# A fused attention block with an FP8-gated product: the groups of batches written out, and VectorE's work put in another order

## The chip, the cores and the metric

One core of one Trainium2 chip runs the whole program in one launch. The metric is the device time of one execution in microseconds (us). Beside it stands a profile: one execution taken by the hardware profiler, with its span, the busy time of every engine and the instructions in order of time. Engines are named PE (TensorE's matmuls), PEld (its weight loads), DVE (VectorE), ACT (ScalarE), POOL (GpSimd) and SP (SyncE, which here only issues DMAs).

## The reference, cut to what matters

The input x is 8 batches of 512 tokens of 512 floats. There are 16 heads of 128.

```python
xn = layernorm(x)                                # no scale, no offset
q, k, v = xn @ W_Q + b_Q, xn @ W_K + b_K, xn @ W_V + b_V     # per head
attn = softmax(causal(q @ k.T / sqrt(128)))
s = sum over heads of (attn @ v) @ W_O + b_O
x_scale = max|xn| / 358.4 ; w_scale = max(max|xn|, max|weight|) / 358.4
y = (fp8(xn / x_scale) * x_scale) @ (fp8(weight / w_scale) * w_scale).T
return x + s * silu(y + bias)
```

`fp8` rounds to the float8 e4m3 grid. All products of the attention are wanted in float32 precision.

## The kernel before, in words

Float32 products are made of three TensorE products each: every operand is split into a `_hi` part that TensorE reads at its fast rate and a rest `_lo` (the value less `_hi`), and `product` (L338) adds hi·hi, hi·lo and lo·hi in PSUM. ScalarE makes each `_hi` by a copy out of PSUM, VectorE each `_lo` by a subtraction, GpSimd the `_lo` of the weights.

**Order of work.** The 8 batches go in 4 groups of 2 (8 tiles of 128 tokens each), the 16 heads in 8 pairs. A *pair* n (0 to 31) is one group with one pair of heads; n divided by 8 is the group. A pair has four *units* k = 0 to 3: batch b = k // 2 of the group, head h = k % 2 of the pair. A unit makes its scores, its softmax and, one unit later, its weighted sum z. While it does so it also projects q and k of the next unit, half of the v of a later batch (`project_v`, L373: two tiles of tokens and both heads at a time) and, where z of both heads is there, the output projection of two tiles (`out_tiles` on TensorE, `add_tiles` on VectorE, which adds the product in `o_ps` to the sums `acc`).

Each engine has its own program, and the order within it is written by hand: the function `pair` stands once per engine, and semaphores tie the engines together. The pairs 0 to 3 are written out (`early=True`: statistics of the later batches, quantised weights), pairs 4 to 6 are a loop (`twice=True`: two tiles of the gate each), and then a loop over the groups holds pair 7 of its group (which brings in the tokens of the next group, `next_group`) and an inner loop over the seven pairs that follow. Pair 31 stands by itself. This is `over_pairs` (L189):

```python
with eng.Fori(0, GROUPS - 1) as group:
    pair(eng.snap(group * HP + (HP - 1)), next_group=eng.snap(group + 1))
    with eng.Fori(0, HP - 1) as m:
        pair(eng.snap(group * HP + HP + m))
pair(PAIRS - 1, last=True)
```

SyncE and GpSimd have like loops of their own.

**Probabilities are turned** for the product with v: VectorE transposes 32x32 blocks (`turn`, L1026), then SyncE writes them to memory and reads them back in the order wanted (L260, L264), ScalarE makes `pT_hi` (L612), VectorE `pT_lo` (`rest_turned`, L1017), and TensorE multiplies (`weigh_v`).

**The gate.** For each tile of tokens VectorE quantises in six steps (`quantise`, L974, L982 to L992: 0 to 3 scale and find the grid's step, 4 and 5 round and write `xq`). TensorE multiplies `xq` with the turned weights (`ffn`, L417), VectorE reads it (`ffn_half_y`), ScalarE takes tanh, VectorE makes `gate` (`ffn_gate`, L971). In an ordinary pair steps 0 to 3 stand in unit 2 ahead of the rest of V, steps 4 and 5 behind it, and TensorE's product stands right behind the scores of unit 3.

**A new group.** In pair 7 of a group the next group's tokens are normalised (`normalise`, L842; batch 0 in unit 0, batch 1 in unit 2) and, in units 1 and 3, turned on TensorE through `o_ps` (`front`, L350), split by ScalarE (`split_x`, L556) and VectorE (`rest_x`, L848). `o_ps` is also where the output projections land, so a `front` waits for `acc_done`, VectorE's `add_tiles` (L999). GpSimd finishes the old group's tiles meanwhile (`finish`, L727: product with the gate, sum with x, store).

On VectorE a unit runs: scores' masks and maxima (L1052), `rowinv`, `rest_turned`, rest of q, `turn`, `ffn_gate`, `add_tiles` (units 1 and 3), rest of k, (`rest_x`), rest of z, (`rest_x`), steps 0 to 3, rest of V, steps 4 and 5, (`normalise`), `add_tiles` (units 0 and 2).

Of the kernel before, what the change touches and what calls it, by code (L numbers as in the profile page):

```python
# [31 lines left out]
P = 128  # L32
BATCH, SEQ, D, HEADS, E = 8, 512, 512, 16, 128
KT = D // P
TT = SEQ // P
# [36 lines left out]
def attention_gated_ffn(nc, x, W_Q, W_K, W_V, W_O, b_Q, b_K, b_V, b_O, ffn_w, ffn_b, out):  # L72
# [9 lines left out]
    with ExitStack() as ctx:  # L82
# [132 lines left out]

        def group_count(n):

            return (n >> 3) * GT

        def ffn_tile(n, k, early, twice, last):  # L220

            if early:
                return 0 if n == FFN_PAIR and k == 2 else None
            if twice and k in (0, 2):
                return n * 2 + (k // 2 - 2 * FFN_PAIR - 1)
            return n if k == (0 if last else 2) else None
# [3 lines left out]
        def _(sp):  # L230
# [35 lines left out]
            def pair(n, early=False, next_group=None, last=False):  # L266
                coming = [held(sp, head(n + 1, h)) for h in range(2)]
                for k in range(4):
# [24 lines left out]
                    if next_group is not None and k == 3:  # L293
                        sp.wait_ge(x_turned, next_group * GT + GT)
                        for b in range(GB):
                            start = TILES - TT if isinstance(next_group, int) else sp.snap(next_group * GT + GT + b * TT)
                            if b == 1 or not isinstance(next_group, int):
                                load_x(b, start)
# [21 lines left out]
            with sp.Fori(0, GROUPS - 2) as group:  # L320
                pair(sp.snap(group * HP + (HP - 1)), next_group=sp.snap(group + 1))
                with sp.Fori(0, HP - 1) as m:
                    pair(sp.snap(group * HP + HP + m))
            pair(PAIRS - 1 - HP, next_group=GROUPS - 1)
            with sp.Fori(PAIRS - HP, PAIRS - 2) as n:
                pair(n)
# [10 lines left out]
        def _(pe):  # L337
# [23 lines left out]
            def project_v(b, half):  # L361

                for i in range(2):
                    at = b * SEQ + (2 * half + i) * P
# [93 lines left out]
            def pair(n, early=False, twice=False, next_group=None, last=False):  # L458
                first = early and n == 0
                for k in range(4):  # L460
# [8 lines left out]
                    tile = ffn_tile(n, k - 1, early, twice, last)  # L469
# [31 lines left out]
                    if more:  # L501
                        if tile is not None:
                            pe.wait_ge(half_y_done, tile + 1)
                        project_qk(1, nh, nb)
                    if next_group is not None and h == 1:
# [4 lines left out]
                    if not (first and k == 0):  # L510
                        owner, pb, ph = (n, (k - 1) // 2, (k - 1) % 2) if k > 0 else (n - 1, 1, 1)
                        weigh_v(u - 1, pb, ph, owner * 4 + 2 * pb + 2)
# [27 lines left out]
        def _(act):  # L540
# [24 lines left out]
            def split_v(b, half, count):  # L565
                act.wait_ge(v_made, count)
                if half == 1:
                    nc.scalar.activation(v_last[:, b, :], q_ps[:, 2 * E:4 * E], ACT.Copy)
                nc.scalar.activation(v_hi[:, b, 2 * half:2 * half + 2, :], q_ps[:].rearrange("p (t e) -> p t e", t=2),  # L569
# [51 lines left out]
            def pair(n, early=False, twice=False, next_group=None, last=False):  # L621
                first = early and n == 0
                for k in range(4):
# [12 lines left out]
                    tile = ffn_tile(n, k - 1, early, twice, last)  # L636
# [18 lines left out]
                    front = next_group is not None and h == 1  # L655
                    if front:
# [3 lines left out]
                    if not begin:  # L660
                        owner, pb, ph = (n, (k - 1) // 2, (k - 1) % 2) if k > 0 else (n - 1, 1, 1)
                        split_z(u - 1, head(owner, ph), pb, ph)
# [4 lines left out]
                    if front:  # L667
                        for t in range(2, TT):
                            split_x(b, t, next_group * GT + b * TT + t + 1)
# [7 lines left out]
                    if not (last and k >= 2):  # L677
                        split_v(1 if k < 2 else 0, h, n * 4 + 3 + k)
                    if k == 1 and not last:
# [16 lines left out]
        def _(pool):  # L696
# [81 lines left out]
            with pool.Fori(0, GROUPS - 1) as group:  # L778
                pair(pool.snap(group * HP + (HP - 1)), group=group)
                pair(pool.snap(group * HP + HP), done_group=group)  # L780
                with pool.Fori(1, HP - 1) as m:
                    pair(pool.snap(group * HP + HP + m))
# [6 lines left out]
        def _(dve):  # L789
# [66 lines left out]
            def rest_v(b, half, count):  # L856
                dve.wait_ge(v_hi_done, count)
                tiles = slice(2 * half, 2 * half + 2)
# [181 lines left out]
            def pair(n, early=False, twice=False, next_group=None, last=False):  # L1040
                first = early and n == 0
                for k in range(4):
# [3 lines left out]
                    quantised, gated = (ffn_tile(n, step, early, twice, last) for step in (k, k - 1))  # L1046
# [41 lines left out]
                    front = next_group is not None and h == 1  # L1088
                    if front:
                        for t in range(2):  # L1090
                            rest_x(b, t, next_group * GT + b * TT + t + 1)
# [3 lines left out]
                    if front:  # L1095
                        for t in range(2, TT):
                            rest_x(b, t, next_group * GT + b * TT + t + 1)
                    if quantised is not None:
                        quantise(quantised, range(0, 4))
                    if not (last and k >= 2):  # L1100
                        rest_v(1 if k < 2 else 0, h, n * 4 + 3 + k)
                    if quantised is not None:
                        quantise(quantised, range(4, 6))
                    if next_group is not None and h == 0:

                        dve.wait_ge(x_loaded[b], next_group * 16 + 16)
                        for t in range(TT):
                            normalise(b * TT + t, next_group * GT + b * TT + t)
                    if early:
# [48 lines left out]
```

## Time and profile before

| what | value |
|---|---|
| time, median of 3 runs | 2073.4 us (2070.44 to 2074.57) |
| the profiled execution, its time | 2071.78 us |
| its span, first to last instruction | 2070.2 us |
| PE busy | 1989.5 us, 96% |
| DVE busy | 1501.2 us, 73% |
| ACT busy | 1277.6 us, 62% |
| POOL busy | 454.8 us, 22% |

The profiled execution lies 1.6 us below the median of the runs, and 1.6 us of it lie around the span. Busy time of PE is the sum of its matmuls' durations; a wait of PE shows as idle time ahead of an instruction, in square brackets, with what released it.

### The profile page before, as it was taken

The numbers are of one execution on the slowest core, as the hardware profiler recorded it, in microseconds if no ns is written. First come the engines' busy times: TensorE is split into PE (matmuls) and PEld (weight loads), VectorE is DVE, ScalarE is ACT, GpSimd is POOL, SyncE is SP. The second block draws the span as 40 slices with busy tenths as digits, with TensorE's granted clock in tenths as the row PEclk, the third lists the DMA queues.
The fourth block names the chain that finished last, engine by engine and source line by source line (L and its number), as shares of the span: only waits on it lengthen the run. The fifth ranks groups of instructions, "written<-read, shape, count | busy, mean of one in ns | idle before, by whom it ended". The sixth has DMA issues, their size and how long they took to land.

```text
span 2070.2 us, 36354 instructions
## 1 busy us (share of the span) xinstructions
PE 1989.5 (96%) x10831; PEld 1709.1 (83%) x10831; DVE 1501.2 (73%) x3395; ACT 1277.6 (62%) x2976; POOL 454.8 (22%) x281
## 2 busy tenths in 40 slices
PE   7999999999899999999899999999899999999997
PEld 6788788888788888888778888888788888888886
DVE  7777877777777766776767777667676777776686
ACT  3776656567565666665556656666565566566663
POOL 2111111111541111111153111111125211111113
PEclk9999999999999999999999999999999999999998
DMA  5554454343754434444365444344335544443433
GB/s 166 161 160 125 122 158 118 111 127 98 214 146 116 119 115 123 129 129 117 90 198 143 122 114 119 116 122 129 105 111 167 153 121 123 114 118 117 122 106 102
DMA packets 214971, 267.35 MB, mean 129 GB/s; under 512 B 14544, under 2 KB 177920, under 8 KB 214912
## 3 DMA queue, kind: packets, MB, share of 16 engines
q1 hardware_dynamic: 210432, 252.00, 42.9%
q0 software_dynamic: 4480, 14.68, 2.1%
q8 instruction: 22, 0.36, 0.1%
q14 instruction: 37, 0.30, 0.1%
HBM read 175.01 MB, written 91.62 MB: 129 GB/s over the span
## 4 chain that ended last, share of the span: by engine, by line
PE 75%; DVE 13%; issue 5%; ACT 5%; DMA 1%; DVEq 0%; SPq 0%; ACTq 0%
PE q_ps L340 10%; PE q_ps L342 9%; PE q_ps L341 9%; PE k_ps L340 5%; PE k_ps L341 5%; PE k_ps L342 5%; PE o_ps L340 4%; PE o_ps L342 4%; PE o_ps L341 4%; DVE quant_v L984 3%; PE z_ps L340 3%; PE z_ps L342 3%; PE z_ps L341 3%; PE scores_ps L340 2%; PE scores_ps L342 2%
## 5 line engine op out<-in xcount | busy, mean ns | idle before, releaser
L630 ACT ACTIVATE probs<-probs,least 128x128 f32<-128x128 f32 (+3 forms) x512 | 282.3, 553 | 358.8 <-DVE least L1052 357.3
L340 PE MATMUL q_ps<-wv_hi,xT_hi 128*128 128x256 f32 x1024 | 300.6, 294 | 2.1 <-DVE q_lo L853 1.6
L342 PE MATMUL q_ps<-wv_hi,xT_lo 128*128 128x256 f32 x1024 | 290.0, 283 | 0.0
L341 PE MATMUL q_ps<-wv_lo,xT_hi 128*128 128x256 f32 x1024 | 289.9, 283 | 0.0
L708 POOL TENSOR_TENSOR wqk_lo<-raw_qk,wqk_hi 128x1024 fp32r<-128x1024 f32 x64 | 170.0, 2656 | 534.3 <-ACT wqk_hi L543 534.3
L708 POOL TENSOR_TENSOR wo_lo<-raw_qk,wo_hi 128x1024 fp32r<-128x1024 f32 x32 | 78.2, 2445 | 928.2 <-ACT wo_hi L551 928.2
L1017 DVE TENSOR_TENSOR pT_lo<-turned,pT_hi 128x512 fp32r<-128x512 f32 x254 | 200.5, 822 | 72.1 <-ACT pT_hi L612 72.1
L646 ACT ACTIVATE probs<-probs,rowinv 128x128 f32<-128x128 f32 (+3 forms) x512 | 245.0, 555 | 0.0
L1052 DVE CUSTOM_DVE_ANT_0 probs<-scores_ps,mask 128x128 f32<-128x128 f32 (+3 forms) x512 | 222.0, 486 | 17.5 <-issue 14.4
L1037 DVE STREAM_TRANSPOSE turned<-probs 128x128 f32<-128x128 f32 x762 | 233.6, 367 | 0.0
L340 PE MATMUL q_ps<-xT_hi,wqk_hi 128*128 128x512 f32 x512 | 215.4, 421 | 4.2 <-DVE v_lo L859 4.2
L859 DVE TENSOR_TENSOR v_lo<-q_ps,v_hi 128x512 fp32r<-128x512 f32 x128 | 88.2, 689 | 172.2 <-ACT v_hi L569 171.7
L340 PE MATMUL o_ps<-wo_hi,z_hi 128*128 128x512 f32 x512 | 204.5, 399 | 6.1 <-DVE z_lo L1023 3.2
L342 PE MATMUL o_ps<-wo_hi,z_lo 128*128 128x512 f32 x512 | 203.5, 397 | 0.0
L341 PE MATMUL o_ps<-wo_lo,z_hi 128*128 128x512 f32 x512 | 202.7, 396 | 0.0
L342 PE MATMUL q_ps<-xT_hi,wqk_lo 128*128 128x512 f32 x512 | 202.6, 396 | 0.0
L341 PE MATMUL q_ps<-xT_lo,wqk_hi 128*128 128x512 f32 x512 | 201.7, 394 | 0.0
L340 PE MATMUL k_ps<-xT_hi,wqk_hi 128*128 128x512 f32 x512 | 199.7, 390 | 0.0
L341 PE MATMUL k_ps<-xT_lo,wqk_hi 128*128 128x512 f32 x512 | 199.4, 390 | 0.0
L340 PEld LDWEIGHTS q_ps<-wv_hi,xT_hi 128*128 128x128 f32 x1024 | 197.1, 192 | 2.6 <-issue 1.8
L342 PE MATMUL k_ps<-xT_hi,wqk_lo 128*128 128x512 f32 x512 | 199.2, 389 | 0.0
L341 PEld LDWEIGHTS q_ps<-wv_lo,xT_hi 128*128 128x128 f32 x1024 | 197.0, 192 | 0.0
(128 smaller groups left out, 4599.3 us busy)
## 6 DMA issues: line engine op xcount, KB each, us to landing
turned_rows<-turned SPq DMA_DIRECT2D x127, 640.0 KB, 3.0
turned<-turned_rows SPq DMA_DIRECT2D x508, 160.0 KB, 3.4
raw_qk<-in_L_attn_W_Q_dram SPq DMA_DIRECT2D x64, 256.0 KB, 3.9
raw_qk<-in_L_attn_W_K_dram SPq DMA_DIRECT2D x64, 256.0 KB, 4.3
raw_v<-in_L_attn_W_V_dram SPq DMA_DIRECT2D x32, 512.0 KB, 5.1
raw_qk<-in_L_attn_W_O_dram SPq DMA_DIRECT2D x32, 512.0 KB, 4.9
xn<-in_L_attn_x_dram SPq DMA_DIRECT2D x8, 1024.0 KB, 9.6
xres<-in_L_attn_x_dram POOLq DMA_DIRECT2D x28, 256.0 KB, 3.6
```

The lines of the kernel that those rows point to most:

```text
L340: nc.tensor.matmul(ps, left_hi, right_hi, start=first, stop=False, skip_group_check=True)
L341: nc.tensor.matmul(ps, left_hi, right_lo, start=False, stop=False, skip_group_check=True)
L342: return nc.tensor.matmul(ps, left_lo, right_hi, start=False, stop=last, skip_group_check=True)
L630: e = nc.scalar.activation(probs[:, cols], probs[:, cols], ACT.Exp, bias=least[:, i:i + 1], scale=-1.0, accum_out=rowsum[:, i:i + 1])
L646: nc.scalar.activation(probs[:, cols], probs[:, cols], ACT.Copy, scale=rowinv[:, i:i + 1]).then_inc(scaled, 1)
L708: nc.gpsimd.tensor_tensor(lo, raw, hi.bitcast(F32), ALU.subtract).then_inc(done, 1)
L859: nc.vector.tensor_tensor(v_lo[:, b, tiles, :], q_ps[:].rearrange("p (t e) -> p t e", t=2), v_hi[:, b, tiles, :].bitcast(F32), ALU.subtrac ...
L984: ins = nc.vector.tensor_scalar(quant_v[:], quant_v[:], inv_xw[:, 0:1], None, ALU.mult)
L1017: nc.vector.tensor_tensor(pT_lo[:, :, c0 * B:c1 * B], turned[:, :, c0:c1, :].rearrange("p a x c -> p a (x c)"), pT_hi[:, :, c0 * B:c1 * B] ...
L1037: ins = nc.vector.transpose(block, keys)
L1052: nc.vector.tensor_tensor_reduce(probs[:, cols], scores_ps[:, S_AT[i]:S_AT[i] + (i + 1) * P], mask[:, (TT - 1 - i) * P:], -SCALE, BIG, ALU ...
```

## The change

The loop over groups is written out in Python on each engine; within each group the inner loop over seven pairs stays a loop. Quantising moves in ordinary pairs from unit 2 to unit 0 (steps 0 to 3, behind the rest of z) and unit 1 (steps 4 and 5, ahead of the rest of k); in pairs 0 to 6 and in the last it stays in its place. TensorE's product of the gate does not move. V's halves swap: the first half is now tiles 2 and 3, the second tiles 0 and 1, so `v_last` (a copy of tile 3) is written in units 0 and 2 in place of 1 and 3. In units 1 and 3 of a pair with a new group, VectorE adds the sums ahead of `turn`, and the new tokens go behind z (tiles 0 and 1) and behind V (tiles 2 and 3) on TensorE, ScalarE and VectorE; batch 1 is normalised in unit 2 ahead of the rest of V.

```diff
@@ over_pairs (SyncE and GpSimd alike) @@
-            with eng.Fori(0, GROUPS - 1) as group:
-                pair(eng.snap(group * HP + (HP - 1)), next_group=eng.snap(group + 1))
-                with eng.Fori(0, HP - 1) as m:
-                    pair(eng.snap(group * HP + HP + m))
+            for group in range(GROUPS - 1):
+                start = (group + 1) * HP
+                pair(start - 1, next_group=group + 1)
+                with eng.Fori(start, start + HP - 1) as n:
+                    pair(n)
+        def v_tiles(half):
+            return slice(2, TT) if half == 0 else slice(0, 2)
...
+        def quantise_steps(n, k, place, early, twice, last):
+            if early or twice or last:
+                tile = ffn_tile(n, k + 1, early, twice, last)
+                return None if tile is None else (tile, {"after z": range(0, 4), "after v": range(4, 6)}.get(place, ()))
+            steps = {(0, "after z"): range(0, 4), (1, "before k"): range(4, 6)}
+            return (n, steps[k, place]) if (k, place) in steps else None
@@ TensorE, pair @@
-                    if next_group is not None and h == 1:
-                        base = next_group * GT + b * TT
-                        pe.wait_ge(acc_done, n * 8 + 2 * k - 2)
-                        for t in range(2):
-                            front(b, t, base + t + 1)
                     if not (first and k == 0):
                         ...
                         weigh_v(u - 1, pb, ph, owner * 4 + 2 * pb + 2)
                     if next_group is not None and h == 1:
-                        for t in range(2, TT):
+                        base = next_group * GT + b * TT
+                        pe.wait_ge(acc_done, n * 8 + 2 * k - 2)
+                        for t in range(2):
                             front(b, t, base + t + 1)
                     ...
                         project_v(1 if k < 2 else 0, h)
+                    if next_group is not None and h == 1:
+                        for t in range(2, TT):
+                            front(b, t, base + t + 1)
@@ ScalarE: split_x 0, 1 behind split_z; split_x 2, 3 behind split_v; v_last where half == 0 @@
...
@@ VectorE, pair @@
-                    if more:
-                        turn(u)
-                    if gated is not None:
-                        ffn_gate(gated)
...
-                    if h == 1 and not first or k == 3:
+                    front = next_group is not None and h == 1
+                    if front:
                         add_tiles()
+                    if more:
+                        turn(u)
+                    if gated is not None:
+                        ffn_gate(gated)
+                    if (h == 1 and not first or k == 3) and not front:
+                        add_tiles()
+                    quantise_part("before k")
                     if more:
                         rest_qk(1, u + 1, next_head)
...
                         rest_z(u - 1, head(owner, ph), pb, ph)
                     if front:
-                        for t in range(2, TT):
+                        for t in range(2):
                             rest_x(b, t, next_group * GT + b * TT + t + 1)
...
+                    if next_group is not None and k == 2:
+                        normalise_batch()
+                    quantise_part("after z")
                     if not (last and k >= 2):
                         rest_v(1 if k < 2 else 0, h, n * 4 + 3 + k)
+                    if front:
+                        for t in range(2, TT):
+                            rest_x(b, t, next_group * GT + b * TT + t + 1)
+                    quantise_part("after v")
+                    if next_group is not None and k == 0:
+                        normalise_batch()
```

## Rows read from the trace of the kernel before

**Rows 1.** The page, busy time of each engine, share of the span, instructions.

```profile
PE 1989.5 (96%) x10831; PEld 1709.1 (83%) x10831; DVE 1501.2 (73%) x3395; ACT 1277.6 (62%) x2976; POOL 454.8 (22%) x281
```

**Rows 2.** Waits of PE, whole span: for whom, us in total, times, longest.

```profile
PE z_ps L340 <- DVE pT_lo L1017: 17.0, 5, 6.7
PE o_ps L350 <- DVE acc L999: 15.5, 3, 5.2
PE k_ps L417 <- DVE xq L992: 13.8, 28, 1.9
```

**Rows 3.** Timeline, PE: start, duration, instruction, times, idle before and releaser.

```profile
461.86 1.04 PE L417 MATMUL k_ps<-ffn_wT,xq 128*128 128x512 bf16 x4 [0.37 <-DVE xq L992]
...
524.60 1.04 PE L417 MATMUL k_ps<-ffn_wT,xq 128*128 128x512 bf16 x4 [0.17 <-DVE xq L992]
...
539.16 1.96 PE L350 MATMUL o_ps<-ident,xn 128*128 128x128 f32 x8 [5.24 <-DVE acc L999]
...
555.01 0.40 PE L340 MATMUL z_ps<-pT_hi,v_hi 128*128 128x512 f32 x1
...
556.74 0.36 PE L340 MATMUL q_ps<-wv_hi,xT_hi 128*128 128x256 f32 x1
...
585.13 0.50 PE L340 MATMUL z_ps<-pT_hi,v_hi 128*128 128x512 f32 x1 [0.25 <-DVE pT_lo L1017]
...
596.57 1.04 PE L417 MATMUL k_ps<-ffn_wT,xq 128*128 128x512 bf16 x4 [1.88 <-DVE xq L992]
...
961.69 1.04 PE L417 MATMUL k_ps<-ffn_wT,xq 128*128 128x512 bf16 x4 [0.37 <-DVE xq L992]
...
989.87 0.76 PE L340 MATMUL z_ps<-pT_hi,v_hi 128*128 128x512 f32 x1 [6.71 <-DVE pT_lo L1017]
...
1033.18 1.04 PE L417 MATMUL k_ps<-ffn_wT,xq 128*128 128x512 bf16 x4 [0.17 <-DVE xq L992]
...
1104.78 1.04 PE L417 MATMUL k_ps<-ffn_wT,xq 128*128 128x512 bf16 x4 [1.74 <-DVE xq L992]
...
1469.88 1.04 PE L417 MATMUL k_ps<-ffn_wT,xq 128*128 128x512 bf16 x4 [0.37 <-DVE xq L992]
...
1541.28 1.04 PE L417 MATMUL k_ps<-ffn_wT,xq 128*128 128x512 bf16 x4 [0.17 <-DVE xq L992]
...
1613.11 1.04 PE L417 MATMUL k_ps<-ffn_wT,xq 128*128 128x512 bf16 x4 [1.74 <-DVE xq L992]
```

**Rows 4.** Windows: busy us (x instructions) of each engine; PEclk, DMA share, GB/s.

```profile
530.00:545.00 15.00, 9.77 (x48) 8.43 (x47) 10.57 (x17) 8.48 (x19) 10.96 (x11) 0.77 0.48 142
```

**Rows 5.** Chain that ended last, 975 to 990: start, us, what.

```profile
976.97 4.15 issue
...
981.30 3.49 issue
```

**Rows 6.** DMA queues, 970 to 990: packets, MB, share of 16 engines.

```profile
q14 instruction: 4, 0.03, 0.4%
```

**Rows 7.** DMA queues, 620 to 960: the only queue with packets.

```profile
q1 hardware_dynamic: 33584, 40.54, 42.3%
```

**Rows 8.** Timeline, DVE, units 2 and 3 of pair 7, unit 0 of pair 8.

```profile
519.19 2.51 DVE L984 TENSOR_SCALAR quant_v<-quant_v,inv_xw 128x512 f32<-128x512 f32 x1
...
524.47 1.91 DVE L842 TENSOR_SCALAR xn<-xn,mv,rstd 128x512 f32<-128x512 f32 x4
...
530.87 4.01 DVE L1017 TENSOR_TENSOR pT_lo<-turned,pT_hi 128x512 fp32r<-128x512 f32 x2 [0.55 <-ACT pT_hi L612]
...
535.47 1.79 DVE L1037 STREAM_TRANSPOSE turned<-probs 128x128 f32<-128x128 f32 x6
...
537.76 1.27 DVE L999 TENSOR_TENSOR acc<-o_ps,acc 128x512 f32<-128x512 f32 x2
...
560.53 0.69 DVE L859 TENSOR_TENSOR v_lo<-q_ps,v_hi 128x512 fp32r<-128x512 f32 x1 [1.44 <-ACT v_hi L569]
```

**Rows 9.** Timeline, POOL, unit 2 of pair 7.

```profile
518.80 2.62 POOL L708 TENSOR_TENSOR wqk_lo<-raw_qk,wqk_hi 128x1024 fp32r<-128x1024 f32 x1 [6.75 <-ACT wqk_hi L543]
```

More of the change, by code:

```diff
@@ L222, in ffn_tile @@
             if early:
[L223 to L226, printed above, removed]
+                return 0 if n == FFN_PAIR and k == 3 else None
+            if twice:
+                return n * 2 + (k // 2 - 2 * FFN_PAIR - 1) if k in (1, 3) else None
+            return n if k == (1 if last else 3) else None
+        def quantise_steps(n, k, place, early, twice, last):
[4 more added lines that the diff above has]
+            return (n, steps[k, place]) if (k, place) in steps else None
         @block.sync
@@ L319, in _ @@
                 pair(n)
[L320 to L326, printed above, removed]
+            for group in range(GROUPS - 1):
+                start = (group + 1) * HP
+                pair(start - 1, next_group=group + 1)
+                with sp.Fori(start, start + HP - (1 if group < GROUPS - 2 else 2)) as n:
+                    pair(n)
             pair(PAIRS - 2)
@@ L468, in pair @@
                         turn_ffn_weight()
-                    tile = ffn_tile(n, k - 1, early, twice, last)
+                    tile = ffn_tile(n, k, early, twice, last)
                     if tile is not None:
@@ L504, in pair @@
                         project_qk(1, nh, nb)
+                    if not (first and k == 0):
+                        owner, pb, ph = (n, (k - 1) // 2, (k - 1) % 2) if k > 0 else (n - 1, 1, 1)
+                        weigh_v(u - 1, pb, ph, owner * 4 + 2 * pb + 2)
                     if next_group is not None and h == 1:
@@ L635, in pair @@
                         split_turned(u - 1)
-                    tile = ffn_tile(n, k - 1, early, twice, last)
+                    tile = ffn_tile(n, k, early, twice, last)
                     if tile is not None:
@@ L655, in pair @@
                     front = next_group is not None and h == 1
+                    if not begin:
+                        owner, pb, ph = (n, (k - 1) // 2, (k - 1) % 2) if k > 0 else (n - 1, 1, 1)
+                        split_z(u - 1, head(owner, ph), pb, ph)
                     if front:
@@ L777, in _ @@
                 pair(n)
[L778 to L782, printed above, removed]
+            for group in range(GROUPS - 1):
+                start = (group + 1) * HP
+                pair(start - 1, group=group)
+                pair(start, done_group=group)
+                with pool.Fori(start + 1, start + HP - 1) as n:
+                    pair(n)
             pair(PAIRS - 1, last=True, group=GROUPS - 1)
@@ L1045, in pair, with quantise_part @@
                     begin = first and k == 0
-                    quantised, gated = (ffn_tile(n, step, early, twice, last) for step in (k, k - 1))
+                    gated = ffn_tile(n, k, early, twice, last)
+                    def quantise_part(place):
+                        part = quantise_steps(n, k, place, early, twice, last)
+                        if part is not None:
+                            quantise(*part)
                     for i in range(TT):
@@ L1095, in pair, with normalise_batch @@
                     if front:
-                        for t in range(2, TT):
+                        for t in range(2):
                             rest_x(b, t, next_group * GT + b * TT + t + 1)
[L1098 to L1104, printed above, removed]
+                    def normalise_batch():
                         dve.wait_ge(x_loaded[b], next_group * 16 + 16)
@@ L1108, in pair @@
                             normalise(b * TT + t, next_group * GT + b * TT + t)
+                    if next_group is not None and k == 2:
+                        normalise_batch()
+                    quantise_part("after z")
+                    if not (last and k >= 2):
+                        rest_v(1 if k < 2 else 0, h, n * 4 + 3 + k)
+                    if front:
+                        for t in range(2, TT):
+                            rest_x(b, t, next_group * GT + b * TT + t + 1)
+                    quantise_part("after v")
+                    if next_group is not None and k == 0:
+                        normalise_batch()
                     if early:
```

27 lines of the change are left out of this document (9 added, 18 removed).

## The prediction, made before the changed kernel was run

> **What bounds the kernel now.** I read the page first: PE is busy for 1989.5 us of the span, the next engine for 1501.2 [rows 1]. So PE sets the time, and a change can only win what PE waits or make PE wait anew. The 80.7 us in which PE is idle (2070.2 less 1989.5) are the whole prize. The list of waits then says for whom it waits: z for `pT_lo`, the new tokens for `acc`, the gate's product for `xq` [rows 2]; the rest are waits in the prologue and in the last pair, which the change leaves as they are. The timeline of PE says where: one wait for `acc` in unit 3 of each pair with a new group (5.24 us at 539.16, two more alike), one large wait for `pT_lo` where the loop over groups begins again (6.71 us at 989.87, and again one group later), and a small wait for `xq` in every ordinary pair, 0.37 us, which is 0.17 where a new group comes in and 1.7 to 1.9 in the pair after it [rows 3].
>
> A wait costs more than its own length, as PE comes out of it slowly: the granted clock was 0.77 in the 15 us around the wait at 539.16 [rows 4], so part of them ran at the lower of its two levels, 1.2 GHz. I therefore price the large waits by intervals between two products of the gate, which stand at the same place of every pair. From pair 6 to pair 7 it is 524.60 - 461.86 = 62.74 us: new tokens come in (unit 1) and nothing large waits. That is the clean interval with new tokens.
>
> **The loop written out.** From pair 14 to 15 the interval is 1033.18 - 961.69 = 71.49 us, from 22 to 23 it is 1541.28 - 1469.88 = 71.40 [rows 3]. The same work took 62.74, so the jump back costs 8.75 + 8.66 = 17.4 us. The chain there shows VectorE with nothing to wait for and still not starting: 4.15 and 3.49 us of "issue" [rows 5], and in those 20 us four packets on the queue that carries instructions [rows 6]. I read this as code being fetched again behind a far jump. The inner loops' jumps back cost nothing: from 620 to 960, where pairs go round the inner loop, no instruction packet moves at all [rows 7]. Written out, there is no far jump. The new code is read straight on, as in pairs 7 and 8 today, where PE shows no such wait. I take all of 17.4 off. The bounds: 17.4, and less if falling out of an inner loop costs a fetch (rival 2).
>
> The Trainium skill (Runtime: NRT & Kernel Launch, Instruction fetch mechanics) says that fetching ahead is sequential and that a taken branch to code outside a small window stalls until it is fetched. The trace agrees, with 7.64 us at this jump.
>
> **The new group's tokens, unit 3.** From pair 7 to 8, 15 to 16 and 23 to 24 the intervals are 71.97, 71.60 and 71.83 us [rows 3]; the same kind of pair without the waits is 62.74, so 9.23 + 8.86 + 9.09 = 27.2 us are at stake. This holds the wait for `acc`, its slow clock, and the longer wait for `xq` behind it. Does it go? On VectorE, `acc` is late for two reasons. First, unit 2 runs over: quantising starts with an instruction of 2.51 us and ends when normalising begins at 524.47 [rows 8]. Second, in unit 3 `turn` (from 535.47) and the gate stand ahead of the sums (from 537.76), which end at 537.76 + 1.27 = 539.03. The change takes 537.76 - 535.47 = 2.3 us away directly. In unit 2 quantising goes, but normalising takes its place, beside GpSimd's `wqk_lo` (518.80 to 521.42, [rows 9]). The instruction of 2.51 us started at 519.19 and ended at 521.70, just behind it; four of the same kind took 1.91 at 524.47, or 0.48 each, where GpSimd was idle. So I let normalising be held until 521.5, need some 1.5 us more, then the rest of V (0.69) and two sums (1.27): 525.0, where the sums of unit 2 end today at 524.47 + 1.91 + 1.27 = 527.6. That is 2.6 us earlier, and `acc` of unit 3 is there at 539.03 - 2.6 - 2.3 = 534.1. TensorE is done with k at 539.16 - 5.24 = 533.92, and z now goes first: 556.74 - 555.01 = 1.73 us elsewhere, so the sums are wanted at 535.65. They come 1.5 us early. The two `rest_turned` of 4.01 us keep their place ahead of them; z wants the second at 533.92, and it ends 2.6 us ahead of 530.87 + 4.01 = 534.88, at 532.3. Tiles 2 and 3 follow V, behind which their `xT_lo` is long made.
>
> What is late next: `turn` now stands behind the sums, so blocks come back closer to the next unit's z. In the one such case in the trace z waited 0.25 us (585.13). I allow 0.7 us in each group, 2.0 in all; the bounds are 0 and the 9 us of today. The unit 1 case has no wait today, and its sums go ahead of `turn` as well: 1.27 us later, and again z of the next unit may want it, at no more than the same price. It is inside the 2.0.
>
> The Trainium skill (SBUF — State Buffer, Who interferes with whom) says that VectorE in a two-port mode and GpSimd shut each other out for a whole instruction. The trace agrees at 521.42 and 521.70, and the rule speaks against normalising in unit 2; rival 1 is what it would do if I have its price too low.
>
> **Quantising in units 0 and 1.** 18 ordinary pairs (9 to 14, 17 to 22, 25 to 30) lose a wait of 0.37: 6.7 us. Six pairs with or right behind a new group still have 0.17 in the clean interval: 1.0 us. The wait goes for certain, as `xq` is now made some two units ahead of the product. What pays? In unit 0 the four steps are one of 0.69 and three of about 0.48 (nearest rows: the rest of V and normalising, [rows 8]), 2.1 us, ahead of the rest of V, which today waits 1.44 us for ScalarE at 560.53. So V's rest comes 0.7 us later, still ahead of the next q, which starts a whole scores' time behind it. Steps 4 and 5 add 1.4 us in unit 1, where the output projection stands between q and k on TensorE. GpSimd's weights' rests fall in units 1, 2 and 3, so in unit 0 the 2.51 should shrink to about 0.5. I price this at nothing; bounds: 0 to 2.1 us in each of 24 pairs (rival 4).
>
> **V's halves.** The same instructions; `v_last` moves from units 1 and 3 to 0 and 2, where ScalarE has less behind it. Early waits may move by a few tenths each way. Nothing.
>
> **The sum.** 17.4 + 27.2 + 6.7 + 1.0 = 52.3 us off, 2.0 on: 50.3 of the profiled execution's 2071.78, so 2021.5. The median of the runs lies 1.6 above that execution; I say 2022.
>
> **Rivals.**
>
> 1. *The new tokens still wait.* Normalising is held longer than I say, or the blocks come back late, and unit 3 (or the next z) waits 2 to 4 us in each group, with its slow clock half as much again: 3 to 6 us more, three times, 9 to 18 us. Time 2031 to 2040. For it: VectorE has little slack there, and GpSimd's `finish` is in the same stretch. Against: 1.5 us of cover by the rows. Chance 0.19.
>
> 2. *Falling out of a loop costs a fetch.* There are three exits of inner loops; each at up to 8.7 us gives 17 to 26 us back: 2039 to 2048. For it: VectorE's two pieces of issue could in part belong to the code behind the inner loop. Against: the exit of the loop over pairs 4 to 6 lies in the clean interval, and shows nothing. Chance 0.13.
>
> 3. *The inner loops fetch at every turn*, which ends on the other side. The place of each loop's code changes, and if an engine's body no longer fits where code is held, all 18 jumps back cost what the far one does: 18 x 8.7 = 157 us on, 107 net, 2178. From six such turns on the gain is gone (50.3 / 8.7). Against: two inner loops lie at two places today, and neither fetches. Chance 0.05.
>
> 4. *The quantising only moves its wait.* If the 2.1 us of unit 0 reach PE in all 24 pairs, 50 us come back and nothing changes: 2072. Against: 1.44 us of them lie in a wait, and PE has other work. Chance 0.03.
>
> **How the numbers follow.** As forecast: chance 0.60, with its own range of 2016 to 2030 (all waits gone and nothing new: 2071.8 - 53 = 2019, less a few for what small waits elsewhere give). The range from 2016 to 2042 takes in rival 1 and the lower half of rival 2, and leaves out rivals 3 and 4 and the upper half of 2. What a measurement here can tell from no change is 0.2%, 4 us: faster 0.60 + 0.19 + 0.13 = 0.92, same 0.03, slower 0.05.
>
> **What would show it.** Right: PE waits for `acc` L999 and for `xq` drop to what the first seven pairs leave (0.17 + 3 x 0.37 = 1.3 us for `xq`), the issue pieces on VectorE are gone, the multiplication by the scale takes 0.5 us in 24 pairs, pair 7 to 8 takes some 63 us. Wrong: instruction packets in the inner loops; issue on VectorE at 14 to 15; waits of PE for `v_lo` or `k_lo` in units 1 and 2; waits for `xT_lo` or `pT_lo` where the new group begins.

## The result, and the profile after

The changed kernel takes 2014.2 us (median of 4 runs, 2011.6 to 2015.1) where the kernel before took 2071.9 beside it (median of 4, 2069.7 to 2074.6): a ratio of 0.9719, 95% interval 0.9702 to 0.9736. The forecast was 2022 with a range of 2016 to 2042: the direction and the larger part of the 58 us were foreseen, but the measured time lies 7.8 us below the forecast and 1.8 below the range. The profiled execution of the changed kernel took 2014.6 us, its span is 2012.6 us and its mean granted clock 0.991 (0.984 before).

The page, busy time of each engine, answering to [rows 1]:

```profile
PE 1963.0 (98%) x10799; PEld 1707.4 (85%) x10831; DVE 1464.8 (73%) x3395; ACT 1283.4 (64%) x2976; POOL 446.9 (22%) x281
```

PE's idle time fell from 80.7 to 49.6 us (2012.6 less 1963.0), and as 32 records of PE are missing (10831 less 10799, of some 0.23 us each), to about 42. That is some 38 of the 57.6 us by which the span shrank. The other 19 are busy time that became shorter: part of it is clock, another part will turn out to be waits that this column counts as PE's work.

The list of waits of the changed kernel, PE and its weight loads (us in total, times, longest), answering to [rows 2]:

```profile
PE o_ps L362 <- DVE xT_lo L861: 7.1, 2, 3.7
...
PE z_ps L352 <- DVE pT_lo L1030: 6.3, 4, 2.6
...
PEld q_ps L352 <- DVE v_lo L872: 5.4, 3, 2.9
...
PEld k_ps L429 <- DVE xq L1005: 3.0, 4, 0.8
...
PE k_ps L429 <- DVE xq L1005: 2.2, 4, 0.6
...
PE scores_ps L384 <- DVE k_lo L866: 2.1, 2, 1.7
```

The new tokens' wait for `acc`, 15.5 us before, is gone from the list. New in it are waits for `k_lo` behind a new group and for `xT_lo` at one (3.43 of the 7.1 us; the other 3.7 lie in the prologue). The two rows of PEld are those to remember.

The timeline of PE in the changed kernel, products of the gate (with one missing record in each, hence x3) and the waits at the new groups, answering to [rows 3]:

```profile
461.39 0.81 PE L429 MATMUL k_ps<-ffn_wT,xq 128*128 128x512 bf16 x3 [0.60 <-DVE xq L1005]
...
523.11 0.81 PE L429 MATMUL k_ps<-ffn_wT,xq 128*128 128x512 bf16 x3
...
569.88 0.49 PE L384 MATMUL scores_ps<-k_first,q_first 128*128 128x128 f32 x2 [1.69 <-DVE k_lo L866]
...
578.33 0.50 PE L352 MATMUL z_ps<-pT_hi,v_hi 128*128 128x512 f32 x1 [0.93 <-DVE pT_lo L1030]
...
587.96 0.81 PE L429 MATMUL k_ps<-ffn_wT,xq 128*128 128x512 bf16 x3
...
947.80 0.81 PE L429 MATMUL k_ps<-ffn_wT,xq 128*128 128x512 bf16 x3
...
1009.51 0.81 PE L429 MATMUL k_ps<-ffn_wT,xq 128*128 128x512 bf16 x3
...
1033.86 0.48 PE L352 MATMUL z_ps<-pT_hi,v_hi 128*128 128x512 f32 x1 [1.54 <-DVE pT_lo L1030]
...
1073.63 0.81 PE L429 MATMUL k_ps<-ffn_wT,xq 128*128 128x512 bf16 x3
...
1495.21 0.81 PE L429 MATMUL k_ps<-ffn_wT,xq 128*128 128x512 bf16 x3
...
1513.30 1.94 PE L362 MATMUL o_ps<-ident,xn 128*128 128x128 f32 x8 [3.43 <-DVE xT_lo L861]
...
1562.34 0.81 PE L429 MATMUL k_ps<-ffn_wT,xq 128*128 128x512 bf16 x3
```

Pair 14 to 15, where the loop jumped back, now takes 1009.51 - 947.80 = 61.71 us (71.49 before), as much as pair 6 to 7 (523.11 - 461.39 = 61.72). The pairs with the tokens, 7 to 8, 15 to 16 and 23 to 24, take 64.85, 64.12 and 67.13 (71.97, 71.60, 71.83 before).

To see where the time came from I divided the two timelines of PE into units, from the start of one unit's scores to the start of the next, and took after less before, in sums over the profile:

| units | count | before, mean us | after, mean us | sum of the change, us |
|---|---|---|---|---|
| ordinary pairs, units 0 and 2 | 36 | 14.95, 14.94 | 14.77, 14.78 | -6.2 |
| all other units 0 and 2, without the kinds below | 22 | | | -3.5 |
| ordinary pairs, unit 3 | 18 | 16.19 | 15.65 | -9.6 |
| new group, unit 0 (the far jump) | 3 | 20.73 | 14.79 | -17.8 |
| new group, units 1 and 3 | 6 | 16.88, 25.11 | 16.51, 18.88 | -19.8 |
| pair behind, unit 3 | 3 | 17.60 | 15.65 | -5.9 |
| pair behind, units 0 and 1 | 6 | 14.96, 14.77 | 15.61, 15.57 | +4.3 |

All units together give -58.5. The prologue took 1.9 us more (first scores at 39.59 rather than 37.71), but over the executions below it lies anywhere from 37.5 to 39.8, whatever the kernel, so the change has no part in it that could be told.

The first two lines of the table are what the prediction had no term for: 9.7 us in units in which it expected nothing. Nearly all of it is the difference between 14.94 and 14.77, some 0.17 us in a unit, and the list of PE's waits in the kernel before had no row that would pay it. The list of the waits of PE's *weight loads* had. These two rows of the kernel before stand in the same view as [rows 2]:

```profile
PEld k_ps L417 <- DVE xq L992: 26.0, 28, 2.3
...
PEld q_ps L340 <- DVE v_lo L859: 23.0, 60, 2.9
```

So 60 times the weight load of q waited for the rest of V. One such place in the kernel before, the start of unit 0 of pair 9 (timeline; ScalarE, VectorE, weight load and matmul):

```profile
610.62 0.38 ACT L568 ACTIVATE v_last<-q_ps 128x256 f32<-128x256 f32 x1 [2.10 <-PE q_ps L342]
610.90 0.59 ACT L569 ACTIVATE v_hi<-q_ps 128x512 fp32r<-128x512 f32 x1
...
611.52 0.69 DVE L859 TENSOR_TENSOR v_lo<-q_ps,v_hi 128x512 fp32r<-128x512 f32 x1 [2.22 <-ACT v_hi L569]
...
612.00 0.39 PE L342 MATMUL scores_ps<-k_hi,q_lo 128*128 128x512 f32 x1
...
612.27 0.19 PEld L340 LDWEIGHTS q_ps<-xT_hi,wqk_hi 128*128 128x128 f32 x1 [0.31 <-DVE v_lo L859]
612.27 0.50 PE L340 MATMUL q_ps<-xT_hi,wqk_hi 128*128 128x512 f32 x1
...
612.84 0.40 PE L342 MATMUL q_ps<-xT_hi,wqk_lo 128*128 128x512 f32 x1
```

And the same place in the changed kernel:

```profile
601.78 0.60 ACT L581 ACTIVATE v_hi<-q_ps 128x512 fp32r<-128x512 f32 x1 [2.09 <-PE q_ps L354]
...
602.41 0.69 DVE L872 TENSOR_TENSOR v_lo<-q_ps,v_hi 128x512 fp32r<-128x512 f32 x1 [1.94 <-ACT v_hi L581]
...
603.17 0.19 PEld L352 LDWEIGHTS q_ps<-xT_hi,wqk_hi 128*128 128x128 f32 x1
...
603.17 0.39 PE L354 MATMUL scores_ps<-k_hi,q_lo 128*128 128x512 f32 x1
603.39 0.39 PE L352 MATMUL q_ps<-xT_hi,wqk_hi 128*128 128x512 f32 x1
...
603.86 0.39 PE L354 MATMUL q_ps<-xT_hi,wqk_lo 128*128 128x512 f32 x1
```

V and q share `q_ps`, so q must wait until VectorE has read V out of it. Before, ScalarE made the copy `v_last` ahead of `v_hi`: 0.28 us from start to start. VectorE's `v_lo` then ended at 612.21, and the weight load of q, which otherwise runs beside the product ahead of it (603.17 in the second fence), came behind it, at 612.27. PE shows no idle time for this; its product of 612.27 only reads 0.50 rather than 0.39. But from the last product of the scores to the third of q it is 612.84 - 612.00 = 0.84 us rather than 603.86 - 603.17 = 0.69. A matmul's listed length hides such a delay: the product of 612.00 is listed to 612.39, though in a row the next one starts 0.22 us behind it (603.17 and 603.39), so a delay of up to 0.17 us shows as busy time. With the halves swapped, no copy stands ahead of `v_hi` in units 1 and 3, and `v_lo` is there before q is wanted. In units 0 and 2, where the copy stands now, it costs nothing, as the output projection lies between V and the next q: in unit 0 of pair 9 the copy starts at 613.75, `v_lo` ends at 615.56, and q starts at 618.15.

The Trainium skill (TensorE: Matmul & The Clock Gate, Step-by-step: what each phase is for) says that the next tile's weights are loaded while the present matmul runs. The trace agrees: the load at 603.17 starts with the product of 603.17, whereas the late one starts 0.27 us behind the start of the product ahead of it (612.27 and 612.00).

### The profile page after: what moved, and what is told of

Its sections match the earlier page's. It is cut to its first block, busy times and chain, and to the rows that moved or that the text cites. A ratio compares the mean times of both kernels' runs of the same rounds, so it can differ in the third digit from the quotient of the medians.

```text
span 2012.6 us, 35714 instructions
## 1 busy us (share of the span) xinstructions
PE 1963.0 (98%) x10799; PEld 1707.4 (85%) x10831; DVE 1464.8 (73%) x3395; ACT 1283.4 (64%) x2976; POOL 446.9 (22%) x281
## 4 chain that ended last, share of the span: by engine, by line
PE 86%; DVE 6%; ACT 3%; DMA 2%; issue 2%; SPq 0%; DVEq 0%; ACTq 0%
PE q_ps L352 11%; PE q_ps L353 11%; PE q_ps L354 11%; PE o_ps L352 5%; PE o_ps L354 5%; PE o_ps L353 5%; PE k_ps L352 5%; PE k_ps L353 5%; PE k_ps L354 5%; PE z_ps L352 3%; PE z_ps L354 3%; PE z_ps L353 3%; PE scores_ps L352 3%; PE scores_ps L353 3%; PE scores_ps L354 3%
## 5 line engine op out<-in xcount | busy, mean ns | idle before, releaser
L720 POOL TENSOR_TENSOR wqk_lo<-raw_qk,wqk_hi 128x1024 fp32r<-128x1024 f32 x64 | 162.5, 2539 | 499.7 <-ACT wqk_hi L555 499.7
L352 PE MATMUL q_ps<-xT_hi,wqk_hi 128*128 128x512 f32 x512 | 208.2, 407 | 3.9 <-DVE v_lo L872 3.9
```

The costliest lines, as they stand in the source:

```text
L352: nc.tensor.matmul(ps, left_hi, right_hi, start=first, stop=False, skip_group_check=True)
L720: nc.gpsimd.tensor_tensor(lo, raw, hi.bitcast(F32), ALU.subtract).then_inc(done, 1)
```

## The experiments

**The swap taken back out of the changed kernel.** One theory was that the copy ahead of `v_hi` pays the 9.7 us, the rival that they come from the other edits.

```diff
 def v_tiles(half):
-    return slice(2, TT) if half == 0 else slice(0, 2)
+    return slice(0, 2) if half == 0 else slice(2, TT)
@@ split_v @@
-    if half == 0:
+    if half == 1:
         nc.scalar.activation(v_last...)
```

> The changed kernel with V's halves in the old order: the first half is tiles 0 and 1, and the copy v_last is made in units 1 and 3 again. Theory A (the copy): in units 1 and 3 the copy stands ahead of v_hi, V's rest comes later by it, and the first weights of the next unit's q wait. The units 0 and 2, which took 14.94 us before and 14.78 after in ordinary pairs, go back to 14.94, about 0.165 us in each of 64 units, 10.6 us in all: some 2025 us. Theory B (something else in the change made units 0 and 2 shorter, such as the moved quantising or the loop written out): the time stays at 2014, and units 0 and 2 at 14.78.

It took 2022.8 us, ratio 0.9761 (0.9747 to 0.9775), 8.5 above the changed kernel. In ordinary pairs units 0 and 2 are back at 14.94 and 14.96. The row of weight loads is back as well:

```profile
PEld q_ps L352 <- DVE v_lo L872: 20.2, 51, 2.9
```

So the swap pays it, and the rival falls. The swap moves the copy and the order of V's tiles together; the third run takes them apart.

**The swap alone, in the kernel before.** The same edit the other way round.

> The kernel before with V's halves swapped and nothing else. Theory A: 64 units at 0.165 us, 10.6 us less: 2061 us. Theory B: no change, 2072.

2061.7 us, ratio 0.9944 (0.9930 to 0.9957): 11.6 us faster by this edit alone. Units 0 and 2 of ordinary pairs take 14.77. The two weight load rows, of which only the second fell:

```profile
PEld k_ps L417 <- DVE xq L992: 25.9, 28, 2.2
PEld q_ps L340 <- DVE v_lo L859: 5.6, 3, 2.9
```

**A copy put back ahead of `v_hi`, halves left swapped.** The swap moves two things: the copy, and the order in which V's tiles are made. This separates them.

```diff
     if half == 0:
         nc.scalar.activation(v_last...)
+    else:
+        nc.scalar.activation(pT_last, q_ps[:, 0:P], ACT.Copy)   # 128x128, read by nobody
     nc.scalar.activation(v_hi...)
```

> The changed kernel with one copy of 128x128 more on ScalarE, from q_ps into pT_last (which is written anew before it is read), ahead of v_hi in units 1 and 3; the halves stay swapped. Theory A (the copy's time ahead of v_hi costs): the copy takes some 0.2 to 0.25 us from start to start, of which about 0.12 was free, so 0.1 to 0.13 us in each of 64 units come back, 6 to 8 us: 2020 to 2022 us. Theory C (it is the order of the tiles, not the copy): the time stays at 2014.

The time, 2016.8 us at 0.9723 (0.9706 to 0.9740), can't be told from the changed kernel's. The units can: 14.84 and 14.83 in place of 14.77 and 14.78, 0.06 to 0.07 back, with 50 waits of the weight load (15.1 us in all, 20.2 with the whole swap undone). That is half the dose expected, and the time of 2020 to 2022 that was expected with it did not come. The copy shows why: it delays `v_hi` by 0.17 us, not by the 0.28 of the larger one.

```profile
598.13 0.28 ACT L582 ACTIVATE pT_last<-q_ps 128x128 f32<-128x128 f32 x1 [2.10 <-PE q_ps L354]
598.30 0.59 ACT L583 ACTIVATE v_hi<-q_ps 128x512 fp32r<-128x512 f32 x1
```

So it is the copy. An estimate from these figures: a delay of 0.28 us costs 0.17 in a unit and one of 0.17 costs 0.06, so in both some 0.11 us are free, and the length of the copy alone gives both. That leaves nothing for the order of the tiles.

**Groups written out alone, in the kernel before.** Only `over_pairs` and its counterparts on SyncE and GpSimd.

> The kernel before with the loop over groups written out on all engines and nothing else. By the prediction: two jumps back at 8.7 us, 17.4 us less, 2054.5 us; the two waits of 6.7 and 6.2 us of z for pT_lo are gone and no instruction packets appear in the inner loops. Rival (leaving an inner loop costs a fetch): part of it stays, and VectorE shows issue at the start of pairs 15 and 23: 2058 to 2065.

2051.0 us, ratio 0.9893 (0.9878 to 0.9908): 22 us faster, 19 to 25 by the interval, against 17.4 expected. At its own place the number is as expected: unit 0 of the three new groups lost 17.3 us together, and both waits for `pT_lo` at the jump are gone. The remaining 5 us lie where the edit changed nothing that I can name (2.6 in unit 3 of the new groups, 2.8 in unit 2 of the first four pairs, where another execution below differs by 1.5 as well). They stay unexplained.

**Quantising moved alone, in the kernel before.** Only `ffn_tile`, `quantise_steps` and the three places on VectorE.

> The kernel before with quantising moved to units 0 and 1 of the ordinary pairs and nothing else. By the prediction: 0.37 us in unit 3 of 18 ordinary pairs, 1.9 us in each pair behind a new group: 12 to 13 us, and in unit 3 of a pair with a new group VectorE comes some 4 us earlier, so that the wait for acc falls from 5.2 to about 1 us: 17 us with the slow clock; about 2043. Theory D (the weight load's wait counts too): unit 3 of an ordinary pair shrinks by 0.53 us, from 16.19 to 15.65, and not by the 0.37 that the matmul's idle time shows: 3 us more, about 2040.

2041.5 us, ratio 0.9850 (0.9836 to 0.9863): 31 us faster, where the prediction's term for quantising was 7.7 (what it takes off at a new group stood in the term for the tokens). The time lies between the two forecasts, 2040 and 2043; the units tell them apart. Unit 3 of an ordinary pair went from 16.186 to 15.651, which is 0.535 for a wait that PE's column showed as 0.37: again the row of weight loads shows it,

```profile
PEld q_ps L348 <- DVE v_lo L867: 23.0, 60, 2.9
...
PEld k_ps L425 <- DVE xq L1000: 3.0, 4, 0.8
```

from 26.0 us to 3.0, with the row for `v_lo` left as it was. Units 0 and 1, where the steps now run, cost nothing (14.937 and 14.772). And unit 3 of the new groups lost 14.4 us, of the 18.7 that the whole change takes from it: once quantising is out of unit 2, most of the wait for `acc` is gone without any new order of the tokens.

**The changed kernel with the old order of tokens, sums and normalising.** The counterpart: everything but that order. The edit puts `front`, `split_x` and `rest_x` back ahead of z and V on the three engines, `turn` and `ffn_gate` ahead of `add_tiles`, and `normalise` to the end of unit 2.

> The changed kernel with the new group's tokens, the sums and the normalising of batch 1 in the old order; loop, quantising and V's halves as changed. Theory E (the new order is needed): sums behind turn and gate leave a wait for acc of 1 to 2.5 us in unit 3 of three pairs, with its slow clock 5 to 10 us: 2019 to 2025. Theory F (once quantising has left unit 2 the old order waits no more, and the new one has a price of its own in the next pair): 2011 to 2015.

2013.6 us, ratio 0.9712 (0.9699 to 0.9726): nothing lost. Waits for `acc` are back (six, 6.1 us in all, the longest 2.3), units 1 and 3 of the new groups take 17.17 and 19.83 (16.51 and 18.88 in the changed kernel), but the pair behind waits less in unit 0 (14.78 rather than 15.61; unit 1 is no better, 15.82 to 15.57). The new order moves the wait from the new group to the pair behind it.

**Trying to keep both.** In the first group of the changed kernel unit 1 of the pair behind waits because its blocks come back late. Timeline of SyncE, issues (start, duration), and of ScalarE, which waits for the blocks:

```profile
538.68 1.18 SPq L245 DMA_DIRECT2D xn<-in_L_attn_x_dram  x2
547.86 0.34 SPq L273 DMA_DIRECT2D turned_rows<-turned  x1
554.51 1.78 SPq L277 DMA_DIRECT2D turned<-turned_rows  x4
...
560.79 0.31 ACT L622 ACTIVATE pT_last<-turned 128x128 f32<-128x128 f32 x1 [3.84 <-DMA turned<-turned_rows]
```

From the store at 547.86 to the reading back at 554.51 it is 6.65 us, where the median store lands 3.0 us after its issue; two loads of x, 1 MB each, were issued 9 us ahead of it. So I issued them in unit 2 of the pair behind:

```diff
-    if next_group is not None and k == 3:
+    if x_behind is not None and k == 2:      # pair(start, x_behind=group + 1)
         ... load_x(b, ...)
```

> The changed kernel with the loads of the group after next (two of 1 MB) issued in unit 2 of the pair behind, not in unit 3 of the pair with the new group. Theory G (these loads now meet the next unit's store of the turned blocks, which took 6.65 us from issue to the loads behind it at 547.86): units 0 and 1 of the pair behind lose 1.94 and 2.39 us in three groups, so 4 us less than the changed kernel: about 2011. Rival (the store is slowed by GpSimd's transfers, which stay): no change, 2014 to 2015.

2013.7 us, 0.9723 (0.9710 to 0.9737). The 4 us of the theory did not come. The wait in unit 1 of the pair behind is gone (14.77), but the late store went along with the loads: behind the two loads in their new place it is 5.92 and 6.14 us from the store to the reading back, and z of the pair after it waits for `pT_lo`, 1.33 and 0.61 us. Unit 0 of the pair behind still waits (15.92). With the gate's product put behind the first two new tiles as well:

```diff
-    if gated is not None:
+    if gated is not None and not front:
         ffn_gate(gated)
...
         rest_x(b, t, ...)                    # t = 0, 1
+    if gated is not None and front:
+        ffn_gate(gated)
```

> As the one with the late loads, and in unit 3 of a pair with a new group the gate's product stands behind the first two new tiles' rests, not ahead of the rest of k. In the third group of the changed kernel it took 4.81 us beside GpSimd and the tokens waited 3.43 us. If this is common: 4 us less in each of three groups, 2000 to 2005; if it is a chance of one in three groups, 1 to 2 us less: 2009 to 2010.

2013.8 us, 0.9721 (0.9708 to 0.9734), within neither forecast: unit 3 of the new groups is 17.40 in all three, and z waits eight times for `pT_lo`, 12.4 us in all (four times, 6.3, in the changed kernel). Then, from the changed kernel again, `turn` ahead of the sums, so that the blocks leave earlier:

```diff
-    if front:
-        add_tiles()
     if more:
         turn(u)
+    if front:
+        add_tiles()
     if gated is not None:
         ffn_gate(gated)
```

> The changed kernel with one thing put back: in units 1 and 3 of a pair with a new group VectorE turns the blocks ahead of the sums again (TensorE, ScalarE and the rest stay in the new order). Theory H (each of the two orders has one wait: sums first make the blocks late for z of the next unit, 0.7 to 2.7 us in some groups; turning first makes acc late by 0.6 to 2.35 us in the old order, which z ahead of the tokens now covers by 1.7 us): both waits mostly go, 3 to 5 us less than the changed kernel on the same chip. Rival (the waits come from GpSimd's port and the transfers and only move): no difference beyond 2 us.

2012.2 us, 0.9711 (0.9694 to 0.9729): the pair behind starts at 15.02 rather than 15.61, unit 3 of the new groups takes 19.87 rather than 18.88, with waits for `xT_lo` of 2.74 and 2.80. The same with one load of x in each of units 0 and 1 of the pair behind:

> As the one with turning first, and the two loads of 1 MB for the group after next are issued one each in units 0 and 1 of the pair behind. If the store of the turned blocks was late because both loads were ahead of it: the late stores (some 6.6 us) go, and another 1 to 2 us. If any place for them meets a store (as units 2 and 3 did): no gain.

2011.1 us, 0.9709 (0.9696 to 0.9722), which can't be told from the others. Six orders of the same work, the changed kernel's own among them, give one time: they choose only where PE waits.

**The changed kernel once more.** How much of these small waits is the kernel, and how much the execution?

> The changed kernel once more, unaltered, on the same chip as the two others, so that they can be set against it: 2014 to 2016 us.

2013.1 us (2009.1 to 2019.5), ratio 0.9729 (0.9715 to 0.9744). In its profile unit 3 of the new groups takes 17.40 in all three, where the first profile of the very same program had 21.84 in the third, and the waits are others: z in each pair behind, none for `k_lo` (timeline of VectorE, PE and, once, GpSimd):

```profile
541.05 3.52 DVE L1030 TENSOR_TENSOR pT_lo<-turned,pT_hi 128x512 fp32r<-128x512 f32 x2 [0.54 <-ACT pT_hi L624]
541.99 1.29 POOL L750 TENSOR_TENSOR acc<-acc,gate 128x512 f32<-128x512 f32 x1
...
544.84 0.47 PE L352 MATMUL z_ps<-pT_hi,v_hi 128*128 128x512 f32 x1 [1.48 <-DVE pT_lo L1030]
...
1026.87 4.07 DVE L1030 TENSOR_TENSOR pT_lo<-turned,pT_hi 128x512 fp32r<-128x512 f32 x2 [0.54 <-ACT pT_hi L624]
...
1031.19 0.47 PE L352 MATMUL z_ps<-pT_hi,v_hi 128*128 128x512 f32 x1 [2.03 <-DVE pT_lo L1030]
...
1514.13 4.00 DVE L1030 TENSOR_TENSOR pT_lo<-turned,pT_hi 128x512 fp32r<-128x512 f32 x2 [0.54 <-ACT pT_hi L624]
...
1518.38 0.47 PE L352 MATMUL z_ps<-pT_hi,v_hi 128*128 128x512 f32 x1 [1.95 <-DVE pT_lo L1030]
```

The pair behind takes 17.32 in unit 0 there (15.61 in the first profile). These waits are not for late blocks: ScalarE finds the blocks there without waiting for them. It is `pT_lo` that takes long, beside a product of GpSimd's `finish`. In ten profiles (before, changed twice, and the runs that took the swap back, added the copy, or moved tokens, loads, the gate or `turn`) there are 30 units 0 of a pair behind, and z waits for `pT_lo` in 14 of them. In 13 of the 14 the two `pT_lo` took 2.82 to 4.07 us, in the 16 without the wait 1.45 to 2.53. A wait of 1 to 3 us at one new group is thus no property of a version; it hangs on when GpSimd's products fall.

## Why the prediction was right, and where it was wrong

**The loop written out.** Right: 17.4 foreseen, 17.8 in the table, 17.3 by the edit alone. Falling out of an inner loop costs nothing: pair 14 to 15 takes as long as 6 to 7, and the units on both sides of the exit take 15.65 and 14.78 us, as in pairs where no loop ends (15.65 and 14.77). So rival 2 is out. VectorE shows no issue there either (955 to 985 us). Rival 3 is out too: the DMA queues of the changed kernel from 630 to 930 us, over an inner loop, hold no instruction packet, as in [rows 7] (from 1110 to 1430 none, from 1600 to 1920 one):

```profile
q1 hardware_dynamic: 31559, 36.76, 43.7%
```

**The new group's tokens.** Nearly right in sum, less in detail. Foreseen were 27.2 off and 2.0 on, 25.2 net; units 1 and 3 of the new groups with the pair behind give 19.8 + 5.9 - 4.3 = 21.4, and 23.0 in the second profile. The price on was too low: the pair behind lost 4.3/3 = 1.4 us in each group, 2.4 in the second profile, not 0.7. The reason given for it, blocks that come back late, holds for the largest wait of the first profile (1.69 us at 569.88); in its second group (1.54 us at 1033.86, behind `pT_lo` of 3.58 us) and in all three of the second profile z waits for a `pT_lo` that runs long beside `finish`. And the reason given for the gain was only in part the right one. Most of the gain comes with quantising leaving unit 2; the order of tokens and sums, to which the prediction gave 2.3 us in each group and the place of z, adds nothing that shows in the time. Normalising was held as foreseen, for instance in the third group, where GpSimd's `wqk_lo` is in its way (timeline, VectorE and GpSimd):

```profile
1489.18 4.00 DVE L855 TENSOR_SCALAR xn<-xn,mv,rstd 128x512 f32<-128x512 f32 x4
...
1489.51 2.48 POOL L720 TENSOR_TENSOR wqk_lo<-raw_qk,wqk_hi 128x1024 fp32r<-128x1024 f32 x1 [6.75 <-ACT wqk_hi L555]
...
1506.42 4.81 DVE L984 SCALAR_TENSOR_TENSOR gate<-quant_m,quant_v 128x512 f32<-128x512 f32 x1
...
1506.48 2.40 POOL L720 TENSOR_TENSOR wqk_lo<-raw_qk,wqk_hi 128x1024 fp32r<-128x1024 f32 x1
```

4.00 us for the four that took 1.91 in [rows 8]. `acc` still came in time, as forecast: 1504.78 in this group (1503.51, and 1.27 for the sums), which is 9.6 us behind the gate's product, where 534.1 was 9.5 behind that of 524.60. What the forecast missed is the last pair of lines: `wqk_lo` also meets the gate's product, 4.81 us rather than 1.6 in the first group, and `xT_lo` behind it is late by 3.43 us. VectorE had come late to it, as the two `pT_lo` took 3.96 us in this unit and 1.84 in the second profile. That has the size of rival 1, in one group of three and through another instruction than its two, and it is not there in the second profile, where the same instruction took 1.69.

The Trainium skill (SBUF — State Buffer, Who interferes with whom) says that a VectorE instruction with two SBUF inputs contends with a GpSimd instruction that reads SBUF. The trace agrees: 4.81 us beside `wqk_lo`, 1.69 in the second profile beside a shorter instruction of `finish` (1.29 us at 1502.25, `wqk_lo` came behind), and 0.65 in an ordinary pair (at 655.35).

**The clock.** The large waits took their slow clock with them. The windows of the changed kernel (columns as in [rows 4]) at the place of the wait for `acc`, around the two waits at 569.88 and 578.33, and around that of 3.43 us:

```profile
523.00:538.00 15.00, 14.93 (x87) 12.96 (x86) 11.75 (x26) 10.67 (x25) 10.70 (x12) 1.00 0.72 214
...
566.00:581.00 15.00, 12.39 (x72) 10.61 (x71) 11.52 (x26) 10.46 (x24) 11.76 (x10) 1.00 0.42 127
...
1506.00:1521.00 15.00, 11.57 (x69) 10.70 (x67) 12.48 (x21) 7.47 (x18) 8.90 (x9) 0.89 0.88 279
```

The granted clock stayed at 1.00 around the first two, and was 0.89 around the third, so part of that stretch ran at the lower level, 1.2 GHz. The interval of 67.13 us, 2.3 longer than the 64.85 with waits of 1.69 and 0.93, has this in it.

**Quantising.** The mechanism was right, the size was not. The wait is gone and the steps hide in units 0 and 1, so rival 4 is out; the multiplication by the scale fell from 2.51 to 0.49 us. The term of 18 x 0.37 = 6.7 measured 9.6, as PE's idle time is not the whole delay. From the last product of the scores to the first of q it was 658.08 - 656.63 = 1.45 us in pair 9 before and is 648.39 - 647.47 = 0.92. Of these 0.53 us the first 0.17 lie under the listed 0.40 us of the product of 656.63, which in a row is followed after 0.23, and only the other 0.37 show as idle.

**V's halves: "Nothing."** This is the step that failed: a term put at nothing. It is worth 9.7 us in the units of the table, 8.5 and 11.6 by the two runs that change nothing else, and it carries the time below the range. The working looked at what ScalarE has behind the copy, and not at what stands behind it on the path: `v_hi`, `v_lo`, and the weight load of the next q. It could have been seen beforehand. The prediction took PE's 80.7 us of idle time for the whole prize and read the list of waits for PE alone; two lines for PEld in the same list held 23.0 us for `v_lo` and 26.0 for `xq`.

By its terms, the forecast of 50.3 us became 17.8 (17.4) + 21.4 (25.2) + 9.6 (7.7) + 9.7 (0) = 58.5. The first three errors nearly cancel: without V's halves it would be 48.8. The parts alone, 11.6 + 22.2 + 31.1 = 65, give more than the 58 of all together: the likely reason, which no run takes apart, is that in each of them the new groups are still held by something larger, and the small waits behind them show only when that is gone. The unexplained 5 us of the loop alone are in this sum as well.

## What to carry to other kernels

Read the waits of the weight loads beside those of the matmuls: a few tenths of a microsecond that repeat in every unit stand there, and not in PE's idle time. Before a copy is priced at nothing, follow what its engine does next to the next user of the same PSUM tile; a copy that nobody needs yet belongs behind one that the path waits for. And where the waits of a stretch move with every placing, and from one execution to the next, find the two engines that meet there, and treat the stretch as full: take work out of it, as the quantising was, rather than put it in another order.

## What the runs showed of the hardware

A weight load that waits 0.31 us for VectorE costs PE some 0.17 us with no idle time in its matmuls, and in one product a wait shown as 0.37 us costs 0.53, as a matmul is listed as 0.40 us long where the next can start 0.23 behind it. Two `pT_lo` of 128x512, each with both inputs in SBUF, took 1.45 us together where GpSimd was idle, and up to 4.07 beside its `finish`. A store of 640 KB, 3.0 us in the median, could be read back only 5.71 to 6.65 us after its issue in five places where two loads of 1 MB had been issued 8 to 9 us ahead of it on the same queue; in other places behind two such loads it was 3.06 to 4.66. One and the same program, in two executions, spent 21.84 and 17.40 us in one unit and 15.6 and 17.3 in another (mean of three), while the time of the two moved by 0.3% (2014.6 and 2009.1).
